# Low parts of the turned tokens: subtracted out of PSUM by VectorE, rounded values of three chunks by GpSimd

## Chip, cores and metric

The kernel runs on all 8 cores of one Trainium2 chip. Each core handles 256 of 2048 tokens as queries and reads all tokens as keys and values; the cores exchange nothing. The metric is the device time of the slowest core in microseconds.

## What is computed

One transformer block with modulated layer norms: attention with 16 heads of width 64, then a mixture of 8 experts of which each token takes two.

```python
h = _layernorm(x) * (1 + ca) + sa
qkv = h @ W_qkv                               # 16 heads, 64 wide
weights = softmax(q @ k.T / 8)                # over 2048 keys
x = x + ga * ((weights @ v) @ W_out)
h = _layernorm(x) * (1 + cb) + sb
top_w, top_i = top_k(h @ Wg, 2)               # 8 experts, two per token
y = (silu(h @ W1[e]) * (h @ W2[e])) @ W3[e]   # hidden width 256
x = x + gb * sum_over_the_two(softmax(top_w) * y)
```

## The kernel before

The weights of queries and keys are multiplied together per head, so that scores are taken directly between the modulated queries (q_high, q_low) and the normalised tokens z. Tokens are in 16 tiles of 128, four tiles to a chunk, four chunks. z_aug holds the normalised tokens by rows; zv_high and zv_low are its value form, and zt_high and zt_low its transposed form, the key form. Products are exact to more bits than one pass gives: each operand is split in a rounded part (high, an fp32r cast) and the remainder (low, the difference), and three matmuls are added: low by high, high by high, high by low.

**The start.** Ahead of the main loop TensorE fills PSUM banks in a fixed order, the keys of START_FILLS (L81), each with a bank number. `fill(name)` (L1132) gives the bank and waits for whoever took the bank's last content; START_TAKES (L83) is the order in which ScalarE takes the banks, counted by the semaphore act_took. z0 to z3 are the transposes of the four chunks of z_aug, low0 to low3 those of zv_low; bk0, m0, m1, q0 and q1 are key weights, query-key weights and queries. The four low fills run on the path zv_high (ScalarE, L680) to zv_low (GpSimd, L472), transposes (TensorE, turn_lows, L1217), zt_low (ScalarE, turned_lows, L672).

**The maxima.** For the softmax, `maximum(u)` on TensorE (L1277) multiplies one block of queries with one chunk of keys and VectorE reduces the bank to its maxima (L926). Unit u of the first eight takes block u % 2 and chunk u // 2, and waits for zt_high of its chunk. These eight rotate over the banks 4, 5 and 1, the later ones over 4 and 5, and each waits until the maximum before it in its bank has been reduced. After maximum 7, VectorE reduces the parts (L931); TensorE turns the result (turn_maxima, L1287), and VectorE writes its negative into row 0 of q_high (negative_rows, L942). The first L1407 matmul waits for that row (neg_ok); the first L1404 matmul needs q_low, VectorE's take_low (L885).

**The loop.** 64 steps of eight groups. A step has six score matmuls of 512 columns, or twelve of 256 (L1404, L1407, L1408), one exp and one cast on ScalarE, the low part on VectorE or GpSimd (L370), and two steps later the value matmuls (L1438, L1439, L1448). Maxima of coming groups are put between. Then follow output, second norm and experts.

The queue of each engine is written by hand in program order. Around the change, TensorE's is: q0, bk0, z1, maxima 0 and 1, z2, m0, maxima 2 and 3, z3, maximum 4, low0, maximum 5, low1, maximum 6, later modulation, maximum 7, m1, maximum 8, low2, maximum 9, q1, turning of the maxima, low3, loop.

Of the kernel before, what the change touches and what calls it, by code (L numbers as in the profile page):

```python
# [20 lines left out]
F32 = mybir.dt.float32  # L21
F32R = mybir.dt.float32r
ALU = mybir.AluOpType
# [56 lines left out]

START_FILLS = {"mods": 0, "bk_first": 4, "own": 2, "z0": 0, "m_first": 5, "q0": 7, "bk0": 0, "z1": 1, "z2": 2, "m0": 0, "z3": 3,  # L81
               "low0": 2, "low1": 3, "m1": 2, "low2": 3, "q1": 6, "low3": 7}
START_TAKES = ("mods", "bk_first", "own", "m_first", "z0", "q0", "bk0", "z1", "z2", "z3", "low0", "m0", "low1", "m1", "low2", "q1",  # L83
               "low3")

EARLY_UNITS = 2

START_AUX = (AUX, AUX + 1, START_FILLS["z1"])
# [8 lines left out]
def build_program():  # L97
# [21 lines left out]
    def sem(name):  # L119
        return ctx.enter_context(nc.semaphore(name))  # L120

    with ctx:
# [87 lines left out]
        max_ok = sem("max_ok")  # L210
        neg_ok = sem("neg_ok")
        row_in = sem("row_in")
        scored = sem("scored")
# [221 lines left out]
        def _(pool):  # L435
# [32 lines left out]
            def values_low(n):  # L468

                tiles = slice(4 * n, 4 * n + 4)  # L470
                pool.wait_ge(zv_high_ok, n + 1)
                pool.tensor_tensor(zv_low[:, tiles, :], z_aug[:, tiles, :], zv_high[:, tiles, :].bitcast(F32), ALU.subtract  # L472
                                   ).then_inc(zv_low_ok, 1)

            for n in range(KEY_CHUNKS):
                chunk_root(n)
            pool.wait_ge(normed["dve"], len(norm_tiles["dve"]))
            for n in range(KEY_CHUNKS):
                values_low(n)

# [137 lines left out]
        def _(act):  # L618
# [51 lines left out]

            def turned_lows(n):
                act.copy(zt_low[:, BANK * n:BANK * (n + 1)], filled_by(f"low{n}")).then_inc(act_took, 1)  # L672

            def values_high(n):

                for by, tiles in norm_tiles.items():
                    if any(t // 4 == n for t in tiles):
                        act.wait_ge(normed[by], len([t for t in tiles if t < 4 * (n + 1)]))
                act.wait_ge(consts, 6)
                act.copy(zv_high[:, 4 * n:4 * n + 4, :], z_aug[:, 4 * n:4 * n + 4, :]).then_inc(zv_high_ok, 1)  # L680

# [16 lines left out]
            start_queries(0)  # L698
            values_high(0)
            key_weights(slice(1, 4), filled_by("bk0")[:, 0:3 * P], act_took)  # L700
            turned_tokens(1)
            normalise(3)
            turned_tokens(2)
            values_high(1)
            act.wait_ge(consts, 1)
            act.wait_ge(silu_c_ok, 1)
            act.activation(c_wide[:, :], ones[:, :], ACT.Copy, scale=silu_c[:, 1:2]).then_inc(c_wide_ok, 1)
            values_high(2)
            turned_tokens(3)
            turned_lows(0)  # L710
            query_key_weights(slice(1, 2), filled_by("m0")[:, 0:2 * P], act_took)
            values_high(3)
            turned_lows(1)
            later_modulation()
            query_key_weights(slice(2, 4), filled_by("m1"), act_took)
            turned_lows(2)
            start_queries(1)
            turned_lows(3)

# [132 lines left out]
        def _(dve):  # L852
# [129 lines left out]
            def take_later(work):  # L982
# [8 lines left out]
                elif work[0] == "q":  # L991
# [3 lines left out]
                                      ).then_inc(later_dve, 1)  # L995

            for u in range(START_UNITS):
                maximum(u)
            maximum(START_UNITS)
# [131 lines left out]
        def _(pe):  # L1131
            def fill(name):  # L1132

                n = start_fills.index(name)
                before = [f for f in start_fills[:n] if START_FILLS[f] == START_FILLS[name]]
                if before:
                    pe.wait_ge(act_took, act_takes.index(before[-1]) + 1)
                    if before[-1] in dve_takes:
                        pe.wait_ge(dve_took, dve_takes.index(before[-1]) + 1)
                return start_bank(name)  # L1140
# [70 lines left out]

            def turn_lows(n):

                bank = fill(f"low{n}")
                pe.wait_ge(zv_low_ok, n + 1)
                for t in range(4 * n, 4 * n + 4):
                    ins = pe.transpose(bank[:, P * (t % 4):P * (t % 4 + 1)], zv_low[:, t, :].bitcast(F32), ident[:, :])  # L1217
                ins.then_inc(filled, 1)

            def turn_tokens(n):  # L1220
# [43 lines left out]
            def maximum(u):  # L1264

                g, b, c = unit_at(u)
                work = ("max", u)
                wait_aux(work)
                if u % UNITS_G == 0:
                    if g < 2:  # L1270
                        pe.wait_ge(act_took, act_takes.index(f"q{g}") + 1)
                    else:
                        pe.wait_ge(later_act, later_act_takes.index(("q", g)) + 1)
                if u < START_UNITS:
                    pe.wait_ge(act_took, act_takes.index(f"z{c}") + 1)
                col = g * BANK + b * P
                pe.matmul(aux_bank(work), q_high[:, col:col + P], zt_high[:, BANK * c:BANK * (c + 1)], start=True, stop=True  # L1277
                          ).then_inc(aux_filled, 1)
# [86 lines left out]
            maximum(4)  # L1365
            turn_lows(0)
            maximum(5)
            turn_lows(1)
            maximum(6)
# [4 lines left out]
            maximum(8)  # L1374
            turn_lows(2)
            maximum(9)
            pe.wait_ge(mods2_taken, 1)
            start_queries(1)
            turn_maxima(0)
            turn_lows(3)  # L1380

            def scores(s, n):
# [8 lines left out]
                if s < 2 and n == 0:  # L1391
                    pe.wait_ge(act_took, act_takes.index(("m0", "low2")[s]) + 1)
                elif n == 0:
                    pe.wait_ge(expd, s - 1)
                if 2 <= s < KEY_CHUNKS and n == 0:
                    pe.wait_ge(act_took, act_takes.index(f"low{s}") + 1)
                if g == 0 and n == 0 and t % (STEPS_G // 2) == 0:
# [22 lines left out]
            def values_high(s):  # L1420

                g, t = divmod(s, STEPS_G)
                if s == 0:
                    pe.wait_ge(act_took, len(act_takes))
                    pe.wait_ge(dve_took, len(dve_takes))
                    pe.wait_ge(zv_low_ok, KEY_CHUNKS)
                elif t == 0:

                    wait_taken([work for work in later if later_in[work] == g][-1])
                if g == GROUPS - 1 and t == STEPS_G // 2:  # L1430
                    pe.wait_ge(aux_taken, UNITS)
                    pe.wait_ge(neg_ok, len(turns))
                pe.wait_ge(high_ok, s + 1)
                for i, (n, at, tile) in enumerate(parts(s)):
# [17 lines left out]
            for s in range(STEPS):  # L1452
# [8 lines left out]
                for w in work[0:1]:  # L1461
                    aux_fill(w)
                if s == 0:
                    turn_lows(3)
                    for w in work[1:2]:
                        aux_fill(w)
                scores(s, 1)
# [147 lines left out]
```

## Time and profile before

| | us |
|---|---|
| median of 3 runs | 277.69 (277.49 to 307.2) |
| profiled execution | 277.72 |
| span of its slowest core (4) | 276.1 |
| spans of all cores | 274.9 to 276.1 |
| TensorE busy | 269.9 (98%) |
| VectorE, ScalarE, GpSimd busy | 204.8, 175.7, 96.9 |

The profile shows one execution of the slowest core. Times are microseconds from the start of its span. PE is TensorE's matmuls, PEld its weight loads, DVE is VectorE, ACT is ScalarE, POOL is GpSimd; L and a number is a line of the kernel. The profile's time of the execution is 1.6 us longer than the span, the part outside the first and last instruction. A timeline merges equal instructions that follow each other: the duration is from the first's start to the last's end, so the distance between two starts is what one costs its engine when it is kept busy.

### The profile page before, as it was taken

The page shows a single profiled execution, that of the slowest core. Times are in us where ns is not written, and L with a number is a line of the kernel's source. Part 1 is how long each engine was busy: PE and PEld are TensorE (multiplying, and loading weights), DVE is VectorE, ACT ScalarE, POOL GpSimd, SP SyncE. Part 2 cuts the span into 40 slices and gives each one's busy share as a digit, 9 for nine tenths or more (in the row PEclk, how much of TensorE's full clock was granted, in tenths as well). Part 3 has the DMA queues.
Part 4 walks back from the last instruction along what each step waited for, and adds up shares of the span by engine and source line. Part 5 has one row for each costly group of instructions (what it writes and reads, how often), then busy time and mean ns, then how long its engine had stood idle before and what let it go on. Part 6 is the DMA issues. An engine that isn't in the chain of part 4 may idle for free.

```text
span 276.1 us, 5289 instructions; the slowest of 8 cores (274.9 to 276.1 us)
## 1 busy us (share of the span) xinstructions
PE 269.9 (98%) x1503; PEld 233.0 (84%) x1503; DVE 204.8 (74%) x352; ACT 175.7 (64%) x221; POOL 96.9 (35%) x151
## 2 busy tenths in 40 slices
PE   7989999999999999999999999999999999999996
PEld 7768999998878888888888888888888889998886
DVE  4966967586868688868888899899978645475781
ACT  2595956467656766567656765666666777665761
POOL 6757395960020000000000699999600000024510
PEclk9999999999999999999999999999999999999999
DMA  6930000000000000000029100000000000000000
GB/s 148 291 80 0 2 0 2 1 0 2 0 0 4 0 0 4 0 0 2 0 108 311 42 0 0 2 0 1 4 0 0 1 2 0 2 0 4 0 1 21
DMA packets 3875, 7.17 MB, mean 26 GB/s; under 512 B 620, under 2 KB 2440, under 8 KB 3464
## 3 DMA queue, kind: packets, MB, share of 16 engines
q1 hardware_dynamic: 3560, 6.70, 8.6%
q8 instruction: 14, 0.23, 0.4%
q10 hardware_dynamic: 288, 0.13, 0.2%
q14 instruction: 13, 0.11, 0.1%
HBM read 6.69 MB, written 0.13 MB: 25 GB/s over the span
## 4 chain that ended last, share of the span: by engine, by line
PE 96%; ACT 1%; issue 1%; POOL 1%; ACTq 0%; POOLq 0%
PE psum L1407 11%; PE psum L1448 11%; PE psum L1404 11%; PE psum L1408 11%; PE psum L1438 11%; PE psum L1439 11%; PE psum L1277 10%; PE psum L1350 3%; PE psum L1146 3%; PE psum L1516 1%; PE psum L1519 1%; PE psum L1517 1%; PE psum L1535 1%; PE psum L1338 1%; PE psum L1173 1%; PE psum L1167 1%
## 5 line engine op out<-in xcount | busy, mean ns | idle before, releaser
L926 DVE TENSOR_REDUCE max_parts<-psum 128x1 f32<-128x512 f32 x128 | 87.0, 689 | 33.5 <-PE psum L1277 31.0
L767 ACT ACTIVATE probs<-psum 128x1024 f32<-128x1024 f32 x63 | 64.7, 1027 | 61.8 <-PE psum L1408 59.1
L370 DVE TENSOR_TENSOR p_low<-probs,p_high 128x1024 fp32r<-128x1024 f32 x58 | 74.7, 1287 | 10.3 <-ACT p_high L772 9.2
L772 ACT CAST p_high<-probs 128x1024 fp32r<-128x1024 f32 x63 | 66.2, 1051 | 8.8
L1404 PE MATMUL psum<-q_low,zt_high 128*128 128x512 f32 (+1 forms) x160 | 58.1, 363 | 0.0
L1407 PE MATMUL psum<-q_high,zt_high 128*128 128x512 f32 (+1 forms) x160 | 55.7, 348 | 0.0
L1408 PE MATMUL psum<-q_high,zt_low 128*128 128x512 f32 (+1 forms) x160 | 55.6, 348 | 0.0
L1438 PE MATMUL psum<-p_high,zv_high 128*128 128x512 f32 (+1 forms) x160 | 53.5, 347 | 0.0
L1439 PE MATMUL psum<-p_high,zv_low 128*128 128x512 f32 (+1 forms) x160 | 53.4, 347 | 0.0
L1277 PE MATMUL psum<-zt_high,q_high 128*128 128x512 f32 x128 | 51.3, 403 | 0.1
L1448 PE MATMUL psum<-p_low,zv_high 128*128 128x512 f32 (+1 forms) x160 | 40.5, 351 | 0.0
L1439 PEld LDWEIGHTS psum<-p_high,zv_low 128*128 128x128 f32 x160 | 30.2, 189 | 4.1
L1407 PEld LDWEIGHTS psum<-q_high,zt_high 128*128 128x128 f32 x160 | 30.2, 189 | 3.9 <-issue 0.2
L1408 PEld LDWEIGHTS psum<-q_high,zt_low 128*128 128x128 f32 x160 | 30.2, 189 | 3.9
L1438 PEld LDWEIGHTS psum<-p_high,zv_high 128*128 128x128 f32 x160 | 30.2, 189 | 3.9
L1404 PEld LDWEIGHTS psum<-q_low,zt_high 128*128 128x128 f32 x160 | 30.3, 189 | 3.3
L545 POOL TENSOR_TENSOR w<-w,gate_rows 128x256 f32<-128x256 f32 x8 | 7.7, 990 | 70.9 <-DMA w<-w_dram 70.9
L1448 PEld LDWEIGHTS psum<-p_low,zv_high 128*128 128x128 f32 x160 | 26.9, 189 | 4.3
L1277 PEld LDWEIGHTS psum<-zt_high,q_high 128*128 128x128 f32 x128 | 24.0, 188 | 4.8 <-issue 0.8
L558 POOL TENSOR_TENSOR w_low<-w,w_high 128x256 fp32r<-128x256 f32 x24 | 20.6, 862 | 0.0
L606 POOL TENSOR_TENSOR rstd<-newton,minus_half 128x1 f32<-128x1 f32 x2 | 2.1, 1060 | 48.8 <-DVE newton L1016 48.8
L554 POOL CAST w_high<-w 128x256 fp32r<-128x256 f32 x24 | 17.4, 729 | 0.1
(163 smaller groups left out, 311.7 us busy)
## 6 DMA issues: line engine op xcount, KB each, us to landing
w<-w_dram SPq DMA_DIRECT2D x3, 1024.0 KB, 10.3
x<-x_dram SPq DMA_DIRECT2D x4, 256.0 KB, 4.9
wv<-wv_dram SPq DMA_DIRECT2D x1, 512.0 KB, 9.0
wout_pairs<-wout_dram SPq DMA_DIRECT2D x2, 256.0 KB, 9.5
wmod<-wmod_dram SPq DMA_DIRECT2D x1, 256.0 KB, 6.6
wk<-wk_dram SPq DMA_DIRECT2D x1, 256.0 KB, 6.8
wq_t<-wq_t_dram SPq DMA_DIRECT2D x1, 256.0 KB, 7.5
wk<-wk_dram SPq DMA_DIRECT2D x1, 192.0 KB, 6.3
```

The source lines that it names most:

```text
L370: engine.tensor_tensor(p_low[:, s % SLOTS, :], probs[:, s % 2, :], p_high[:, s % SLOTS, :].bitcast(F32), ALU.subtract).then_inc(low_ok[by], 1)
L558: pool.tensor_tensor(low, w, high.bitcast(F32), ALU.subtract).then_inc(w_split, 1)
L767: act.activation(probs[:, s % 2, :], psum[:, SCORE + 2 * (s % 2):SCORE + 2 * (s % 2) + 2, :] .rearrange("p a n -> p (a n)"), ACT.Exp, scal ...
L772: act.copy(p_high[:, s % SLOTS, :], probs[:, s % 2, :]).then_inc(high_ok, 1)
L926: dve.tensor_reduce(max_parts[:, g % 2, n:n + 1], aux_bank(work), AX_X, ALU.max).then_inc(aux_taken, 1)
L1277: pe.matmul(aux_bank(work), q_high[:, col:col + P], zt_high[:, BANK * c:BANK * (c + 1)], start=True, stop=True).then_inc(aux_filled, 1)
L1404: pe.matmul(bank, zt_high[:, keys], step_queries(q_low, s), start=True, stop=False)
L1407: pe.matmul(bank, zt_high[:, keys], step_queries(q_high, s), start=False, stop=False)
L1408: ins = pe.matmul(bank, zt_low[:, keys], step_queries(q_high, s), start=False, stop=True)
L1438: pe.matmul(sums(s), zv_high[:, tile, :], high, start=(first_of_sums(s) and i == 0), stop=False)
L1439: pe.matmul(sums(s), zv_low[:, tile, :], high, start=False, stop=False)
L1448: ins = pe.matmul(sums(s), zv_high[:, tile, :], low, start=False, stop=(last_of_sums(s) and i == len(parts(s)) - 1))
```

## The change

- TensorE no longer transposes zv_low: the fills low0 to low3 are gone. VectorE makes zt_low instead, as the difference between the bank with the turned chunk (z0 to z3) and zt_high, right out of PSUM. It does so ahead of its maxima 0, 1, 4 and 6.
- TensorE may write over a bank of a turned chunk only when VectorE has taken its low part too (zt_low_ok): m0 after chunk 0, maximum 2 after chunk 1, m1 after chunk 2. Step 0 of the loop waits for the first low part, step 1 for all four.
- ScalarE no longer copies zt_low, and makes zv_high of chunk 0 only; GpSimd makes zv_high of chunks 1 to 3, each ahead of that chunk's zv_low.
- bk0 moves from bank 0 to bank 6, which nobody has used before it.
- The value matmuls wait for zv_low chunk by chunk rather than for all four at once.

```diff
-START_FILLS = {..., "bk0": 0, "z1": 1, "z2": 2, "m0": 0, "z3": 3,
-               "low0": 2, "low1": 3, "m1": 2, "low2": 3, "q1": 6, "low3": 7}
+START_FILLS = {..., "bk0": 6, "z1": 1, "z2": 2, "m0": 0, "z3": 3,
+               "m1": 2, "q1": 6}
+LOW_IN_FRONT = (0, 1, 4, 6)
...
 # gpsimd
+            def values_high(n):
+                tiles = slice(4 * n, 4 * n + 4)
+                pool.wait_ge(normed["act"], len([t for t in norm_tiles["act"] if t < 4 * (n + 1)]))
+                pool.wait_ge(zv_high_ok, n)
+                pool.tensor_copy(zv_high[:, tiles, :], z_aug[:, tiles, :]).then_inc(zv_high_ok, 1)
             pool.wait_ge(normed["dve"], len(norm_tiles["dve"]))
             for n in range(KEY_CHUNKS):
+                if n:
+                    values_high(n)
                 values_low(n)
...
 # scalar
-            def turned_lows(n):
-                act.copy(zt_low[:, BANK * n:BANK * (n + 1)], filled_by(f"low{n}")).then_inc(act_took, 1)
...
-            values_high(0)
+            values_high()
...
-            values_high(1)
-            values_high(2)
-            turned_lows(0)
-            values_high(3)
-            turned_lows(1)
-            turned_lows(2)
-            turned_lows(3)
...
 # vector
+            def tokens_low(n):
+                cols = slice(BANK * n, BANK * (n + 1))
+                dve.wait_ge(act_took, act_takes.index(f"z{n}") + 1)
+                dve.tensor_tensor(zt_low[:, cols], start_bank(f"z{n}"), zt_high[:, cols].bitcast(F32), ALU.subtract
+                                  ).then_inc(zt_low_ok, 1)
             for u in range(START_UNITS):
+                if u in LOW_IN_FRONT:
+                    tokens_low(LOW_IN_FRONT.index(u))
                 maximum(u)
...
 # tensor, fill(name)
+                    if before[-1][0] == "z":
+                        pe.wait_ge(zt_low_ok, int(before[-1][1:]) + 1)
...
 # tensor, maximum(u)
+                if u == len(START_AUX) - 1:
+                    pe.wait_ge(zt_low_ok, 2)
...
 # tensor, the start's order
-            turn_lows(0)
-            turn_lows(1)
-            turn_lows(2)
-            turn_lows(3)
...
 # tensor, scores(s, n)
-                    pe.wait_ge(act_took, act_takes.index(("m0", "low2")[s]) + 1)
+                    pe.wait_ge(act_took, act_takes.index("m1") + 1)
-                if 2 <= s < KEY_CHUNKS and n == 0:
-                    pe.wait_ge(act_took, act_takes.index(f"low{s}") + 1)
+                if g == 0 and n == 0 and t < STEPS_G // 2:
+                    pe.wait_ge(zt_low_ok, (1, KEY_CHUNKS)[s > 0])
...
 # tensor, values_high(s)
-                    pe.wait_ge(zv_low_ok, KEY_CHUNKS)
+                if g == 0 and t < STEPS_G // 2:
+                    pe.wait_ge(zv_low_ok, t + 1)
```

## Rows read from the trace of the kernel before

**Rows 1.** The page: TensorE's busy tenths in 40 slices of the span

```profile
PE   7989999999999999999999999999999999999996
```

**Rows 2.** Stretch: busy PE, PEld, DVE, ACT, POOL (count), granted clock, DMA share, GB/s

```profile
25.40:50.00 24.60, 24.57 (x180) 23.01 (x179) 18.50 (x29) 16.20 (x21) 14.93 (x10) 1.00 0.01 1
```

**Rows 3.** Timeline of TensorE, 12.9 to 26 us: start, duration, line, work, idle before

```profile
12.99 1.10 PE L1179 MATMUL psum<-a_own,qk 128*128 128x256 f32 x4 [0.16 <-ACT qk L639]
14.35 0.91 PE L1167 MATMUL psum<-cmat_k,wk 128*128 128x128 f32 x6 [0.25 <-ACT zt_high L669]
15.09 0.60 PE L1228 MATMUL psum<-ident,z_aug 128*128 128x128 f32 x4
15.44 0.72 PE L1277 MATMUL psum<-zt_high,q_high 128*128 128x512 f32 x2
...
18.62 0.60 PE L1217 MATMUL psum<-ident,zv_low 128*128 128x128 f32 x4
18.97 0.48 PE L1277 MATMUL psum<-zt_high,q_high 128*128 128x512 f32 x1
20.24 0.63 PE L1217 MATMUL psum<-ident,zv_low 128*128 128x128 f32 x4 [0.79 <-POOL zv_low L472]
20.63 0.48 PE L1277 MATMUL psum<-zt_high,q_high 128*128 128x512 f32 x1
...
21.75 0.48 PE L1277 MATMUL psum<-zt_high,q_high 128*128 128x512 f32 x1
...
23.52 0.48 PE L1277 MATMUL psum<-zt_high,q_high 128*128 128x512 f32 x1
23.84 1.02 PE L1179 MATMUL psum<-a_own,qk 128*128 128x256 f32 x4
24.70 0.38 PE L1287 MATMUL psum<-ident,max_q 128*1 128x128 f32 x2
...
25.42 0.36 PE L1404 MATMUL psum<-q_low,zt_high 128*128 128x256 f32 x1
25.82 0.36 PE L1407 MATMUL psum<-q_high,zt_high 128*128 128x256 f32 x1
```

**Rows 4.** Timeline of ScalarE, 14.6 to 16.9 us

```profile
14.67 0.62 ACT L680 CAST zv_high<-z_aug 128x512 fp32r<-128x512 f32 x1
15.34 0.96 ACT L634 COPY bk_pairs<-psum 64x384 f32<-64x384 f32 x2
16.33 0.59 ACT L669 CAST zt_high<-psum 128x512 fp32r<-128x512 f32 x1
```

**Rows 5.** Timeline of VectorE, 16 to 36 us

```profile
16.03 1.29 DVE L926 TENSOR_REDUCE max_parts<-psum 128x1 f32<-128x512 f32 x2 [1.18 <-PE psum L1277]
...
22.34 0.69 DVE L926 TENSOR_REDUCE max_parts<-psum 128x1 f32<-128x512 f32 x1 [0.44 <-PE psum L1277]
...
23.44 0.69 DVE L926 TENSOR_REDUCE max_parts<-psum 128x1 f32<-128x512 f32 x1
24.04 0.74 DVE L885 TENSOR_TENSOR q_low<-psum,q_high 128x256 fp32r<-128x256 f32 x2
25.26 0.41 DVE L942 TENSOR_SCALAR q_high<-psum 1x256 fp32r<-1x256 f32 x1 [0.47 <-PE psum L1287]
...
27.60 0.68 DVE L885 TENSOR_TENSOR q_low<-psum,q_high 128x512 fp32r<-128x512 f32 x1
28.20 1.39 DVE L926 TENSOR_REDUCE max_parts<-psum 128x1 f32<-128x512 f32 x2
...
35.51 0.68 DVE L994 TENSOR_TENSOR q_low<-psum,q_high 128x512 fp32r<-128x512 f32 x1
```

**Rows 6.** Timeline of GpSimd, 18 to 36 us

```profile
18.82 3.86 POOL L472 TENSOR_TENSOR zv_low<-z_aug,zv_high 128x512 fp32r<-128x512 f32 x3 [2.11 <-ACT zv_high L680]
...
23.91 0.61 POOL L495 CAST qk_high<-qk 128x512 fp32r<-128x512 f32 x1
...
35.50 2.41 POOL L370 TENSOR_TENSOR p_low<-probs,p_high 128x1024 fp32r<-128x1024 f32 x1
```

More of the change, by code:

```diff
@@ L78 @@
 CONST_WOUT = CONST_RANK + 2
-START_FILLS = {"mods": 0, "bk_first": 4, "own": 2, "z0": 0, "m_first": 5, "q0": 7, "bk0": 0, "z1": 1, "z2": 2, "m0": 0, "z3": 3,
-               "low0": 2, "low1": 3, "m1": 2, "low2": 3, "q1": 6, "low3": 7}
-START_TAKES = ("mods", "bk_first", "own", "m_first", "z0", "q0", "bk0", "z1", "z2", "z3", "low0", "m0", "low1", "m1", "low2", "q1",
-               "low3")
+START_FILLS = {"mods": 0, "bk_first": 4, "own": 2, "z0": 0, "m_first": 5, "q0": 7, "bk0": 6, "z1": 1, "z2": 2, "m0": 0, "z3": 3,
+               "m1": 2, "q1": 6}
+START_TAKES = ("mods", "bk_first", "own", "m_first", "z0", "q0", "bk0", "z1", "z2", "z3", "m0", "m1", "q1")
 EARLY_UNITS = 2
+LOW_IN_FRONT = (0, 1, 4, 6)
 START_AUX = (AUX, AUX + 1, START_FILLS["z1"])
@@ L211, in build_program @@
         neg_ok = sem("neg_ok")
+        zt_low_ok = sem("zt_low_ok")
         row_in = sem("row_in")
@@ L669, in turned_tokens, with values_high @@
                 act.copy(zt_high[:, BANK * n:BANK * (n + 1)], filled_by(f"z{n}")).then_inc(act_took, 1)
-            def turned_lows(n):
-                act.copy(zt_low[:, BANK * n:BANK * (n + 1)], filled_by(f"low{n}")).then_inc(act_took, 1)
-            def values_high(n):
+            def values_high():
                 for by, tiles in norm_tiles.items():
-                    if any(t // 4 == n for t in tiles):
-                        act.wait_ge(normed[by], len([t for t in tiles if t < 4 * (n + 1)]))
+                    if any(t < 4 for t in tiles):
+                        act.wait_ge(normed[by], len([t for t in tiles if t < 4]))
                 act.wait_ge(consts, 6)
-                act.copy(zv_high[:, 4 * n:4 * n + 4, :], z_aug[:, 4 * n:4 * n + 4, :]).then_inc(zv_high_ok, 1)
+                act.copy(zv_high[:, 0:4, :], z_aug[:, 0:4, :]).then_inc(zv_high_ok, 1)
             def later_modulation():
@@ L1210, in _ @@
             ins.then_inc(filled, 1)
[L1212 to L1218, printed above, removed]
             def turn_tokens(n):
@@ L1462, in _ @@
                     aux_fill(w)
[L1463 to L1466, printed above, removed]
                 scores(s, 1)
```

## The prediction

> **What bounds the kernel now.** I read the busy tenths first. The PE row stands at 9 in every slice but the first, the third and the last [rows 1], and between 25.40 and 50.00 us TensorE is busy for 24.57 of 24.60 us at a granted clock of 1.00 [rows 2]. The reader is to see there that from 25.4 us on TensorE works without a pause, so that whatever happens on the other engines in the loop costs nothing, and that this change, which touches only the work ahead of the loop and two waits in it, can move the end only by moving the moment at which TensorE's loop gets going. That moment is 25.82 us, the first L1407 matmul of step 0, 0.40 us behind the first L1404 matmul at 25.42, which is only 0.36 us long [rows 3].
>
> Next I read the timelines of the stretch from 13 to 26 us, engine by engine. TensorE still has pauses here: 0.25 us ahead of the bk0 matmuls (14.35) and 0.79 us ahead of the second group of low transposes (20.24), for GpSimd's zv_low [rows 3]. Behind that pause TensorE is what everything follows to 25.42.
>
> **What is taken away.** TensorE loses four groups of four transposes (turn_lows). The first runs from 18.62 to the next start at 18.97 [rows 3]: 0.35 us; four of them are 1.4 us. With the 0.79 us pause in front of the second, 2.2 us is the most that can come off TensorE's front. ScalarE loses four zt_low casts, shaped as its zt_high casts, and three zv_high casts: seven instructions of about 0.6 us [rows 4], some 4 us of its time, none of which TensorE waited for behind 20.24.
>
> **What is added.** VectorE gets four subtractions, 128x512, one operand in PSUM and one in SBUF. The trace has exactly that instruction: L885 for q_low(1) takes 0.68 us, and the next instruction starts 0.60 us behind it [rows 5]. Reductions of a 128x512 bank stand 0.60 apart too (two in 1.29, one alone 0.69) [rows 5]. So four lows cost VectorE 2.4 us, and the question is how much of them lies in its gaps. GpSimd gets three casts 128x512, of which its qk_high cast is one: 0.61 us [rows 6]. Its four zv_low stay 1.29 us each (three in 3.86) [rows 6]. Low 0 follows zv_high(0), which ends at 14.67 + 0.62 = 15.29 [rows 4], at about 15.4; then come three times cast and low with about 0.1 us for each handoff, 15.4 + 1.29 + 3 x (0.61 + 1.29 + 0.2) = 23.0, against 18.82 + 3.86 = 22.68 before. Behind them stand own_high and the split of qk, first wanted by TensorE well inside the loop, and the zv_low themselves, now waited for chunk by chunk from step 2 on (31.5 us): covered by 8 us. Without that cover it would cost the 0.3 us.
>
> **The new front, worked out.** bk0 goes to bank 6 and waits no longer for z0. The q0 matmuls start at 12.99 and a set of the same kind gives way after 0.86 us (23.84 to 24.70), so bk0 starts at 13.85, z1 at 13.85 + 0.74 = 14.59, and maximum 0 at 14.59 + 0.35 = 14.94, just when q_high is ready [rows 3]. On ScalarE bk_pairs used to wait for bk0; now it follows zv_high at its own pace, 14.67 + 0.52 = 15.19 rather than 15.34, and zt_high(1) moves with it from 16.33 to 16.17 and ends at 16.76 [rows 4].
>
> From here VectorE sets the pace. Low 0 lies in its idle time of 1.18 us ahead of 16.03, from 14.85 to 15.53, with maximum 0 right behind it [rows 5]; then low 1 stands ahead of maximum 1 and waits for zt_high(1): it starts at 16.86. Behind it in the queue stand all further maxima, and TensorE waits for it too, since maximum 2 takes bank 1 only after low 1. Low 1 ends at 17.54 and maximum 1 starts at 17.46. TensorE starts maximum 2 at 17.74 (0.2 us for the semaphore and the weights; the rows show 0.15 for the wait at 25.82, which I take as the lower bound, and 0.25 at 14.35 as the upper). Its matmul takes 0.48 us as at 18.97 [rows 3], and with 0.1 us VectorE starts at 18.32, having stood for 0.26 us. Then it runs back to back at 0.60: maximum 3 at 18.92, low 2 at 19.52, maximum 4 at 20.12, maximum 5 at 20.72, low 3 at 21.32, maximum 6 at 21.92, maximum 7 at 22.52 to 23.21. TensorE supplies these in time: maximum 3, z3, maxima 4 and 5 by about 19.4, maximum 6 when zt_high(3) is there (19.9), maximum 7 some 1.1 us behind it (20.63 to 21.75 before, over the same later modulation) [rows 3], all before VectorE asks. But after that the direction turns: maximum 8 needs the bank of maximum 6, maximum 9 that of maximum 7. Maximum 9 therefore starts at 23.21 + 0.2 = 23.41 (23.52 before), q1 at 23.41 + 0.32 = 23.73 (23.84), the turning of the maxima at 23.73 + 0.86 = 24.59 (24.70), and scores at once behind, at 24.93 rather than 25.42 [rows 3]. That 0.49 us is mostly no gain, because L1407 waits for the negative row: 0.56 us after the turning's start (24.70 to 25.26), 0.41 us long, 0.15 us to TensorE [rows 3, 5]. 24.59 + 0.56 + 0.41 + 0.15 = 25.71. VectorE must have q_low behind it by then: maximum 8 follows the end of maximum 7 by 0.41 us as before (22.34 + 0.69 to 23.44), at 23.62, q_low 0.60 later at 24.22 to 24.96 [rows 5], before 25.15; it holds, by 0.2 us.
>
> **The sum.** 25.71 against 25.82: 0.11 us earlier. Of the 2.2 us taken from TensorE about 2.1 come back as its waits for VectorE. From step 0 on the order of the work is the same. The profiled execution took 277.72 us around a span of 276.1, next to the 277.69 median; 277.72 - 0.11 = 277.6.
>
> The bounds: if the four lows lay wholly in VectorE's gaps, the whole 2.2 us would come off, 275.5. If a low took what GpSimd takes for a difference of that width, 1.29 us [rows 6] and not 0.60, the three behind zt_high(1) would add 3 x 0.69 = 2.1 and give 277.6 + 2.1 = 279.7. I stay with 0.60, because it is the same form of instruction and not a neighbour. The handoffs of 0.15 to 0.25 us enter twice, which is 0.1 us either way.
>
> **Where VectorE and GpSimd meet.** The new subtractions fall in the time in which GpSimd is busy without a pause. The trace has one such meeting: q_low(2), 128x512, started at 35.51 on VectorE, one hundredth of a us behind a GpSimd subtraction of 2.41 us, and took 0.68 us, as the one at 27.60 did with GpSimd idle [rows 5, 6]. The Trainium skill (SBUF — State Buffer, Who interferes with whom) says that a VectorE instruction with two SBUF inputs is blocked for the whole of a GpSimd instruction that reads SBUF; the new ones have one of their inputs in PSUM, so by that rule they go free, and the trace agrees.
>
> **The rivals.**
> 1. VectorE is in the way less than I think (16 in 100). For it: VectorE still has idle time in front of single rows up to 25.26 (0.44, 0.47) [rows 5]. Against it: low 1 in front of maximum 1 spoils the gap at 16 us by waiting in it. If two of the lows cost nothing and TensorE's part follows, 1.2 us more, 276.4; 275.5 at the end.
> 2. Slower: VectorE's chain from zt_high(1) to maximum 7 comes out longer (16 in 100). It decides at 0.11 us: three lows at 0.64 instead of 0.60, or one handoff 0.1 us longer. Likely prices are 0.5 to 1 us, 278.5; with the blocked lows of the bound above 279.7, against which the meeting at 35.51 speaks.
> 3. The granted clock falls (4 in 100). TensorE's longest pause becomes about 0.6 to 0.8 us (ahead of maximum 2 and of maximum 8), no longer than the 0.79 us at 20.24 that left the clock at 1.00 [rows 2, 3], but there are more of them and less work between. At 1.2 instead of 2.4 GHz a 5 us piece of the loop takes 10: 282.7.
> The Trainium skill (TensorE: Matmul & The Clock Gate, What's actually happening) has the chip put an idle TensorE back to half rate; here it would have to come from pauses no longer than one that did nothing.
> 4. The change is even (64 in 100): my forecast, 277.6, in its own range 277.1 to 278.1.
>
> **How the numbers follow.** 276.6 to 278.6 leaves out rival 3, the far half of rival 1 and the far part of rival 2, less than 2 in 10. Over 2% is over 5.5 us, about what a measurement of this kernel can tell from no change; nothing in the bounds reaches it on the fast side (1 in 100 left for what I don't see), and on the slow side only rival 3 with a longer stretch (2 in 100). Within 2%: 97.
>
> **What would show it.** Right: the first L1407 at 25.5 to 25.9; VectorE without a gap from 18.3 to 23.2; TensorE idle ahead of maximum 2 and of maximum 8 for VectorE; PE work ahead of the loop 1.4 us less. Wrong: the lows at other than 0.68 us; L1407 earlier than 25.0 (rival 1) or later than 26.3 (rival 2); a PEclk under 1.00; or a new pause inside the loop, which would make the reasoning from the front alone fail.

## The result, and the profile after

The changed kernel takes 278.24 us (median of 22 runs), the kernel before 277.73 beside it: a ratio of 1.0014 [1.0008, 1.002]. That is some 0.4 us slower by the ratio (0.5 by the medians), where 0.1 us faster was forecast: inside the range given, 276.6 to 278.6, and on the other side of no change. A few executions, of either kernel, show a lower granted clock on one die and take 297 to 315 us; ratios, spans and the time outside the span leave them out.

The profiled execution took 278.41 us around a longest span of 275.9. Before, 277.72 stood around 276.1. So the body became shorter and the execution longer. First three lines of the page of before, then the page after:

```profile
PE 269.9 (98%) x1503; PEld 233.0 (84%) x1503; DVE 204.8 (74%) x352; ACT 175.7 (64%) x221; POOL 96.9 (35%) x151
...
q8 instruction: 14, 0.23, 0.4%
...
q14 instruction: 13, 0.11, 0.1%
```

```profile
span 275.9 us, 5254 instructions; the slowest of 8 cores (274.6 to 275.9 us)
...
PE 268.8 (97%) x1487; PEld 231.4 (84%) x1487; DVE 205.8 (75%) x356; ACT 172.1 (62%) x214; POOL 97.5 (35%) x154
...
PE   7988999999999999999999999999999999999996
...
q8 instruction: 13, 0.21, 0.3%
...
q14 instruction: 12, 0.10, 0.1%
```

TensorE has 16 matmuls and their 16 weight loads less (x1487 against x1503), its slices are as full as in [rows 1] but for one in the front (8 for 9), and the queues q8 and q14, which bring instructions, show one packet less each inside the span (13 and 12; 14 and 13 before). The experiments below move q8 with TensorE's stream of instructions and q14 with ScalarE's. The loop, as in [rows 2]: a stretch, then busy PE, PEld, DVE, ACT, POOL, granted clock, DMA share, GB/s.

```profile
25.40:50.00 24.60, 24.20 (x177) 22.93 (x178) 18.56 (x30) 15.59 (x20) 15.10 (x10) 1.00 0.01 1
50.00:270.00 220.00, 219.87 (x1171) 188.02 (x1170) 166.99 (x258) 144.21 (x165) 63.31 (x93) 1.00 0.05 15
```

The clock stayed at 1.00, the upper level of 2.4 GHz. The 0.40 us that are missing in the first stretch are the tail of one wait at its edge, ahead of 25.80. From 50 us on TensorE is busy for 219.87 of 220.00.

The front on TensorE, for [rows 3] (start, duration, line, work, idle before; the q0 matmuls start 0.12 us later than in the profile of before, at 13.11, so 0.12 is to be taken from each number when the two are compared):

```profile
13.11 1.10 PE L1191 MATMUL psum<-a_own,qk 128*128 128x256 f32 x4 [0.17 <-ACT qk L650]
14.05 0.83 PE L1179 MATMUL psum<-cmat_k,wk 128*128 128x128 f32 x6
...
17.82 0.70 PE L1283 MATMUL psum<-zt_high,q_high 128*128 128x512 f32 x2 [0.74 <-DVE zt_low L1002]
...
22.81 1.07 PE L1283 MATMUL psum<-zt_high,q_high 128*128 128x512 f32 x2 [0.25 <-DVE max_parts L927]
23.75 1.10 PE L1191 MATMUL psum<-a_own,qk 128*128 128x256 f32 x4
24.68 0.38 PE L1293 MATMUL psum<-ident,max_q 128*1 128x128 f32 x2
24.82 0.36 PE L1406 MATMUL psum<-q_low,zt_high 128*128 128x256 f32 x1
25.80 0.35 PE L1409 MATMUL psum<-q_high,zt_high 128*128 128x256 f32 x1 [0.62 <-DVE q_high L943]
```

And VectorE, for [rows 5]:

```profile
14.31 0.69 DVE L1002 TENSOR_TENSOR zt_low<-psum,zt_high 128x512 fp32r<-128x512 f32 x1 [0.19 <-ACT zt_high L680]
15.71 0.69 DVE L927 TENSOR_REDUCE max_parts<-psum 128x1 f32<-128x512 f32 x1 [0.71 <-PE psum L1283]
16.98 0.69 DVE L1002 TENSOR_TENSOR zt_low<-psum,zt_high 128x512 fp32r<-128x512 f32 x1 [0.58 <-ACT zt_high L680]
17.59 2.09 DVE L927 TENSOR_REDUCE max_parts<-psum 128x1 f32<-128x512 f32 x3
19.60 0.68 DVE L1002 TENSOR_TENSOR zt_low<-psum,zt_high 128x512 fp32r<-128x512 f32 x1
20.20 1.27 DVE L927 TENSOR_REDUCE max_parts<-psum 128x1 f32<-128x512 f32 x2
21.39 0.68 DVE L1002 TENSOR_TENSOR zt_low<-psum,zt_high 128x512 fp32r<-128x512 f32 x1
21.99 1.27 DVE L927 TENSOR_REDUCE max_parts<-psum 128x1 f32<-128x512 f32 x2
```

The lows take 0.68 to 0.69 us, VectorE works from 16.98 to 23.26 with hardly a gap, and TensorE waits for it in the places forecast: 0.74 us ahead of maximum 2, 0.25 us ahead of maximum 8 (where 0.6 to 0.8 were expected) and 0.62 us for the negative row ahead of the first high part. The first high part of the scores (L1407 before, L1409 after) starts at 25.80 − 0.12 = 25.68, where 25.71 was forecast. As a median over all eight cores it stands 12.70 us behind the q0 matmuls, and stood 12.82 before: 0.12 us gained, 0.11 forecast. The mean of the longest span fell with it, from 276.07 to 275.89 us. (For the 22 executions of before in this measurement only the times are on record; its spans here and below are those of 32 executions taken beside the first experiments, with the same median, 277.73.)

What rose is the rest of the execution, its time less its longest span. Before it lay between 1.57 and 1.68 us in all 32 executions (mean 1.63); after it lies between 1.59 and 2.57 (mean 2.21), in 18 of 22 runs at 2.11 or more. The means add up: −0.18 for the span, +0.58 outside it, +0.40 together.

To see what is there, the DMA view has to be asked for a stretch that reaches beyond the last instruction. Core 7 after, 275 to 279 us (its span ends at 275.9; 40 slices of 0.1 us, the busy share of the DMA engines in tenths, then the queues with packets, MB, share):

```profile
DMA  6200000000000000000200000070000000000000
...
q1 hardware_dynamic: 45, 0.03, 2.4%
q8 instruction: 1, 0.02, 2.0%
q14 instruction: 1, 0.01, 0.5%
```

Core 3, the same stretch; its span ends at 274.6:

```profile
DMA  0000003000000000000000000000000000000000
...
q14 instruction: 1, 0.01, 0.8%
```

Behind the last instruction of core 7 two more packets of instructions arrive: 8 KB for ScalarE (q14) at about 277.0, and 16 KB for TensorE (q8) at about 277.7, 1.8 us behind the end. On core 3 only ScalarE's is late; TensorE's last came at about 268.6, 6.0 us ahead of the end. Core 0 is as core 7, the other five are as core 3. In the kernel before nothing comes behind the end on core 4, and TensorE's last packet came at about 269.5, 6.6 us ahead of it. So the theory for the experiments was: a late fetch of instructions, which the shorter stream has moved behind the last instruction, prolongs the execution. The rivals: the span of some core and not this fetch makes it; or ScalarE's late fetch does, which stands behind the end on every core.

### The profile page after: what moved, and what is told of

It reads as the page before. It is cut to its first block, busy times and chain, and to the rows that moved or that the text cites. A ratio compares the mean times of both kernels' runs of the same rounds, so it can differ in the third digit from the quotient of the medians.

```text
span 275.9 us, 5254 instructions; the slowest of 8 cores (274.6 to 275.9 us)
## 1 busy us (share of the span) xinstructions
PE 268.8 (97%) x1487; PEld 231.4 (84%) x1487; DVE 205.8 (75%) x356; ACT 172.1 (62%) x214; POOL 97.5 (35%) x154
## 4 chain that ended last, share of the span: by engine, by line
PE 95%; issue 2%; DVE 1%; ACT 1%; POOL 0%; DVEq 0%; ACTq 0%; POOLq 0%
PE psum L1409 11%; PE psum L1451 11%; PE psum L1410 11%; PE psum L1406 11%; PE psum L1441 11%; PE psum L1442 11%; PE psum L1283 11%; PE psum L1356 3%; PE psum L1158 3%; PE psum L1518 1%; PE psum L1515 1%; PE psum L1516 1%; PE psum L1534 1%; PE psum L1344 1%; PE psum L1179 1%
## 5 line engine op out<-in xcount | busy, mean ns | idle before, releaser
L372 DVE TENSOR_TENSOR p_low<-probs,p_high 128x1024 fp32r<-128x1024 f32 x58 | 73.4, 1266 | 10.4 <-ACT p_high L773 9.3
L1409 PE MATMUL psum<-q_high,zt_high 128*128 128x512 f32 (+1 forms) x160 | 55.7, 348 | 0.6 <-DVE q_high L943 0.6
L1409 PEld LDWEIGHTS psum<-q_high,zt_high 128*128 128x128 f32 x160 | 30.2, 189 | 4.5 <-issue 0.8
L569 POOL TENSOR_TENSOR w_low<-w,w_high 128x256 fp32r<-128x256 f32 x24 | 22.6, 944 | 0.0
L617 POOL TENSOR_TENSOR rstd<-newton,minus_half 128x1 f32<-128x1 f32 x2 | 1.2, 578 | 48.6 <-DVE newton L1026 48.6
L565 POOL CAST w_high<-w 128x256 fp32r<-128x256 f32 x24 | 15.5, 648 | 0.1
```

Of the source, the lines that this page charges most:

```text
L372: engine.tensor_tensor(p_low[:, s % SLOTS, :], probs[:, s % 2, :], p_high[:, s % SLOTS, :].bitcast(F32), ALU.subtract).then_inc(low_ok[by], 1)
L569: pool.tensor_tensor(low, w, high.bitcast(F32), ALU.subtract).then_inc(w_split, 1)
L1409: pe.matmul(bank, zt_high[:, keys], step_queries(q_high, s), start=False, stop=False)
```

## The experiments

All kernels here compute the whole result. The idle matmuls that some leave out stand there to keep TensorE busy ahead of the loop, and nothing uses what they compute. "Outside" is the time of an execution less its longest span. A ratio is to the kernel before in the same measurement.

**The changed kernel again, and ScalarE alone.** The first is the changed kernel unaltered. The second puts 20 waits that are already fulfilled into ScalarE's loop. The third does the reverse to the kernel before: 109 such waits, so that ScalarE's fetch falls behind the end there.

```diff
 # scalar, each step of the loop from step 10 on, until 20 (in the kernel before: 109, three a step)
+                    act.wait_ge(consts, 1)
```

> The changed kernel once more, beside the kernel before on the same chip. In its first trace the span was 275.9 us (before 276.1) but the execution took 278.41 us, so 2.5 us lay outside the span where before had 1.6. Theory 1 (instruction fetch at the end): the last transfer of ScalarE's instruction queue again falls about 1 us behind the last instruction of the span on every core (before: 12 us ahead of it), and the ratio is again 1.001 to 1.002. Theory 2 (the launch only happened to be uneven in that measurement): the ratio comes out at 0.999 to 1.000 and what lies outside the span is 1.6 us as before.

> The changed kernel with 20 waits on ScalarE for a semaphore that has long been reached, one in each of the steps 10 to 29, so that ScalarE has as many instructions as before again; nothing else is different, and the order of work is the same. Theory 1 (instruction fetch at the end): ScalarE's last fetch moves back to some 12 us ahead of the end, and what lies outside the span falls, by up to 0.7 us if ScalarE's fetch is the one that costs; ratio to before about 0.999 to 1.000. If TensorE's fetch at the end (seen on cores 0 and 7 only) is what costs, ratio stays at 1.001 to 1.002. Theory 2 (the time is lost in the body, or by the extra semaphore): no change against the changed kernel, 1.001 to 1.002.

> The kernel before, with 109 waits for a semaphore long reached on ScalarE, three in each step from step 10 on, which puts ScalarE's last instruction fetch where the changed kernel has it, behind the end; the rest is the kernel before. ScalarE idles for over 60 us in the loop, so the waits themselves should cost nothing. Theory 1 with ScalarE's fetch as the cost: 0.4 to 0.7 us slower than before, ratio 1.0015 to 1.0025, with the same span. Theory 1 with TensorE's fetch as the cost, or theory 2 (body, semaphore): ratio 1.000.

The changed kernel again: 277.93 us, ratio 1.0008 [0.9999, 1.0017], outside 1.61 to 2.39, and in the profiled execution (278.36) TensorE's packet late on cores 1, 5 and 6. By the ratio alone the repeat is not clear of no change; the long time outside the span is there again in 7 of 10. With 20 waits on ScalarE: 277.66, 1.0001 [0.9992, 1.0009], outside from 1.59 to 2.49 in two clusters (6 runs up to 1.71, 5 from 1.99 on). That ratio is near the one expected if ScalarE's fetch were the cost (0.999 to 1.000). But in its profiled execution ScalarE's last packet is back at 12.5 us ahead of the end, and 5 of 11 executions still have the long rest, so the long rest does not need it. In that execution TensorE's packet is late on no core, with the stream of TensorE that the changed kernel has, and outside are 1.6 us. The third decides. Core 3 of it, 275 to 279 us, its span ending at 275.8:

```profile
DMA  5100000000000000000001000000000000000000
...
q14 instruction: 1, 0.01, 0.5%
```

ScalarE's packet arrives 1.3 us behind the end here, and 1.0 us behind it on the other cores (1.0 to 1.3 in the changed kernel), and the time is 277.79 us, ratio 1.0001 [0.9992, 1.001], with 1.59 to 1.68 outside in every run, as in the kernel before. ScalarE's late fetch costs nothing.

**TensorE's stream made longer.** Forty fulfilled waits behind TensorE's last matmul, in the changed kernel with the 20 of ScalarE and without them.

```diff
 # tensor, behind the last matmul
             through_w3(3)
+            for _ in range(40):
+                pe.wait_ge(consts, 3)
```

> As the kernel with 20 more waits on ScalarE, and 40 waits of the same kind on TensorE behind its last matmul, where it has nothing to do for over 2 us before the program ends. Theory 1 (instruction fetch at the end): no core has a transfer of TensorE's or ScalarE's instruction queue behind its last instruction, 1.6 us outside the span, and the ratio to before is that of the front alone, 0.1 us faster as worked out: 0.9993 to 1.0000. Theory 2 (body or semaphore): 1.001 to 1.002 as without the waits. If 40 waits take more than TensorE's idle time there, the span grows and the ratio too.

> The changed kernel with only the 40 waits on TensorE behind its last matmul; ScalarE is as in the change, and its last fetch falls behind the end. Theory 1, now that TensorE's fetch is the suspect (ScalarE's fetch behind the end cost nothing in the kernel before with 109 waits: 1.6 us outside the span in every run): no TensorE fetch behind the end on any core, 1.5 to 1.6 us outside the span in every run, ratio to before 0.9985 to 0.9998. Rival (both queues must be clear, or it is something else of the change): still 2.1 to 2.5 us in a good part of the runs, ratio 1.000 to 1.001.

277.42 us, 0.9989 [0.998, 0.9998], and without ScalarE's waits 277.34 us, 0.9984 [0.9975, 0.9992]. Outside: 1.50 to 1.58 and 1.49 to 1.59, in all 22 runs. Both ratios lie a little below what was expected (0.9993 and 0.9985 at the least). Forty instructions more, and the kernel is 0.6 us faster than the repeat without them (277.93) and 0.9 us faster than the first measurement (278.24), with a span that moved by 0.1 us at most (means 275.94 and 275.76, against 275.89). Core 5 of the second, first 268 to 275 us, then 275 to 279 us; its span ends at 275.8:

```profile
DMA  0000000000000000000000000300000000000397
...
q8 instruction: 1, 0.02, 0.9%
```

```profile
DMA  2000000000000000002000000000000000000000
...
q14 instruction: 1, 0.01, 0.7%
```

TensorE's packet is back inside the span, at 272.4, while ScalarE's is late as before. On all eight cores of both kernels TensorE's packet lies inside the span. The 0.1 us that the rest is now shorter than in the kernel before (1.55 against 1.64 beside it) was not looked into; it stands in every kernel with waits behind TensorE's end (1.49 to 1.59), so 0.1 of what the 40 waits took from the rest may be their own doing and not the packet's.

**TensorE's stream made shorter still.** The changed kernel with the third number of IDLE_WORK at 0. It is used twice, so that two groups of idle matmuls go, 12 matmuls and 12 weight loads (x1475 against x1487): 24 instructions less, where the expectation counts 12.

```diff
-IDLE_BANKS, IDLE_WORK = (START_FILLS["z3"], START_FILLS["q1"]), (14, 4, 2)
+IDLE_BANKS, IDLE_WORK = (START_FILLS["z3"], START_FILLS["q1"]), (14, 4, 0)
```

> The changed kernel with six of the idle matmuls ahead of the start left out (third number of IDLE_WORK 0 rather than 2; they compute nothing that is used), which makes TensorE's stream some 12 instructions shorter still. Theory 1 (TensorE's fetch near the end): the fetch falls behind the end on nearly every core, 2.1 to 2.5 us outside the span in nearly every run, ratio 1.0015 to 1.0025, although less work is done. Rival: as the changed kernel, 1.0005 to 1.0015, with 1.6 us in some runs. If the granted clock falls early without the idle matmuls, it shows below 1.00 in the first stretch.

277.50 us, 0.9994 [0.9985, 1.0003]. The ratio expected was missed and its two parts explain why. Outside grew as the theory has it, to 1.83 to 2.83 in all 11 runs, with the late packet on four cores (0, 2, 4, 7). But the span fell by 0.7, to a mean of 275.22 (by 0.5 against 275.76 with the 40 waits): the idle matmuls had been holding the front up themselves, and the q0 matmuls start some 0.6 us earlier without them. This run also tells whose time it is. The profiled execution took 277.17 us. Its longest span is core 5's, 275.0, with no packet of TensorE behind it; core 4's is 274.7:

```profile
core 4: 274.7 us, clock 1.000
core 5: 275.0 us, clock 0.999
```

Core 4, 275 to 278 us, 40 slices of 0.075 us:

```profile
DMA  0000000004000000000080000000000000000000
...
q8 instruction: 1, 0.02, 2.0%
q14 instruction: 1, 0.01, 1.0%
```

With core 5 and the usual 1.6 the execution would be 276.6. With core 4 and its late packet it is 274.7 + 2.47 = 277.17. The same sum gives 275.9 + 2.51 for core 7 of the changed kernel and 275.8 + 2.56 for core 5 of its repeat. A core with the late packet takes about 2.5 us behind its last instruction, the others 1.6: 0.9 us. These are three executions. Two others of this kernel have 2.64 and 2.83 us outside, more than the sum gives, and no trace of them was kept.

All 14 profiled executions of this document agree with that. TensorE's packet is late in three of them (the changed kernel, its repeat and this kernel), with 2.5, 2.4 and 2.1 us outside. In the other eleven it is late on no core, with 1.5 to 1.7 us outside. Ten of these eleven have a stream for TensorE that is 9 to 40 instructions longer than the changed kernel's; the eleventh, with ScalarE's 20 waits, has the same stream.

**What sets the front.** Two edits, one for VectorE's chain and one for GpSimd alone. The first, with the 40 waits of above, moves low 3 behind maximum 8; the second is the kernel before with nothing but the three zv_high on GpSimd.

```diff
 # the changed kernel + 40 waits
-LOW_IN_FRONT = (0, 1, 4, 6)
+LOW_IN_FRONT = (0, 1, 4, 8)
 # vector, behind the last maximum of the front
+            tokens_low(3)
```

```diff
 # the kernel before; gpsimd
             for n in range(KEY_CHUNKS):
+                if n:
+                    tiles = slice(4 * n, 4 * n + 4)
+                    pool.wait_ge(normed["act"], ...)
+                    pool.wait_ge(zv_high_ok, n)
+                    pool.tensor_copy(zv_high[:, tiles, :], z_aug[:, tiles, :]).then_inc(zv_high_ok, 1)
                 values_low(n)
 # scalar, each at its own place
-            values_high(1)
...
-            values_high(2)
...
-            values_high(3)
```

> The changed kernel with the fourth low part behind maximum 8 instead of ahead of maximum 6, and the 40 waits on TensorE at the end. It tests that VectorE's chain of lows and maxima sets the front. If it does: maxima 6 and 7 end 0.5 to 0.6 us earlier, VectorE's own queue then holds q_low back, and the first L1409 matmul comes 0.2 to 0.3 us earlier than with the 40 waits alone (ratio to it 0.999). If TensorE or ScalarE set the front: no change. If step 1 waits for the fourth low part: a new pause of TensorE ahead of step 1.

> The kernel before with only one part of the change: GpSimd makes zv_high of chunks 1 to 3, each ahead of its zv_low; the low parts of the tokens still go through TensorE and ScalarE. TensorE then has its old number of instructions. By the trace of before, zv_low of chunk 1 would end at 15.4 + 1.29 + 0.1 + 0.61 + 0.1 + 1.29 = 18.8 instead of 20.1, so TensorE's pause of 0.79 us ahead of the second low group goes, and everything behind follows, since TensorE sets the front there: L1407 at about 25.0 instead of 25.8, execution 276.9, ratio 0.997. Rival: another wait takes its place (GpSimd's later lows, the bank of z3 or VectorE), gain under 0.3 us, ratio 0.999 to 1.000.

Low 3 later: 276.96 us, 0.9971 [0.996, 0.9983] (0.9987 of the kernel with the 40 waits alone), and 12.18 us from the q0 matmuls to the first high part (12.71 without the move), 0.52 us less where 0.2 to 0.3 were expected. VectorE's chain sets the front, and low 3 was in its way for nearly its whole 0.60 us. Its VectorE in that stretch, core 3:

```profile
20.13 2.47 DVE L927 TENSOR_REDUCE max_parts<-psum 128x1 f32<-128x512 f32 x4
...
23.42 0.68 DVE L1002 TENSOR_TENSOR zt_low<-psum,zt_high 128x512 fp32r<-128x512 f32 x1
24.01 0.74 DVE L886 TENSOR_TENSOR q_low<-psum,q_high 128x256 fp32r<-128x256 f32 x2
24.68 0.40 DVE L943 TENSOR_SCALAR q_high<-psum 1x256 fp32r<-1x256 f32 x1
```

The four maxima now run without a low between them, and low 3 lies in VectorE's time ahead of q_low.

GpSimd alone: 276.86 us, 0.9967 [0.9954, 0.9979], with 1.60 to 1.68 outside. This is the more telling one: 0.85 us less in the front (11.97 against 12.82). GpSimd first, then TensorE, core 7 (q0 at 13.05):

```profile
16.71 0.61 POOL L483 CAST zv_high<-z_aug 128x512 fp32r<-128x512 f32 x1
17.47 1.28 POOL L472 TENSOR_TENSOR zv_low<-z_aug,zv_high 128x512 fp32r<-128x512 f32 x1
18.70 0.60 POOL L483 CAST zv_high<-z_aug 128x512 fp32r<-128x512 f32 x1
```

```profile
13.05 1.10 PE L1181 MATMUL psum<-a_own,qk 128*128 128x256 f32 x4 [0.16 <-ACT qk L644]
...
19.02 0.48 PE L1279 MATMUL psum<-zt_high,q_high 128*128 128x512 f32 x1
19.44 0.63 PE L1219 MATMUL psum<-ident,zv_low 128*128 128x128 f32 x4
19.83 0.48 PE L1279 MATMUL psum<-zt_high,q_high 128*128 128x512 f32 x1
...
24.63 0.36 PE L1406 MATMUL psum<-q_low,zt_high 128*128 128x256 f32 x1
25.02 0.36 PE L1409 MATMUL psum<-q_high,zt_high 128*128 128x256 f32 x1
```

In the kernel before, GpSimd stood idle for 2.11 us for ScalarE's zv_high and only then began the low part of chunk 1, at 18.82 [rows 6]. With a cast of its own it begins that part at 17.47 and ends it at 18.75, where it ended at about 20.11 before, and the 0.79 us pause of TensorE at 20.24 [rows 3] is gone. TensorE keeps all its transposes and has the high scores at 25.02. The edit also frees ScalarE of three casts, but TensorE's two pauses for ScalarE in the front, 0.16 and 0.25 us, stayed as they were; the one for GpSimd is the one that went.

**The lows alone, and combinations.** The changed kernel with zv_high given back to ScalarE (40 waits behind TensorE's end); then GpSimd's part alone without the two groups of idle matmuls; the same with bk0 in bank 6; and low 3 later without the idle matmuls (34 waits).

```diff
 # the lows alone: the changed kernel + 40 waits; gpsimd
-                if n:
-                    values_high(n)
                 values_low(n)
 # scalar, at their old places
+            values_high(1)
+            values_high(2)
+            values_high(3)
```

```diff
 # GpSimd alone + these two: the shortest kernel
-START_FILLS = {..., "bk0": 0, ...}
+START_FILLS = {..., "bk0": 6, ...}
-IDLE_BANKS, IDLE_WORK = (START_FILLS["z3"], START_FILLS["q1"]), (14, 4, 2)
+IDLE_BANKS, IDLE_WORK = (START_FILLS["z3"], START_FILLS["q1"]), (14, 4, 0)
```

> The changed kernel with ScalarE making zv_high of chunks 1 to 3 again, as before, and the 40 waits on TensorE at the end. It asks what the move to GpSimd is worth once VectorE makes the low parts. If VectorE's chain sets the front, nothing: 12.7 us from the q0 matmuls to the first high score, as with the waits alone, ratio to before 0.998 to 0.999. If ScalarE, with three casts of half a us more, becomes late with zt_high(3) or m0: 0.3 to 1 us more.

> GpSimd's zv_high alone on the kernel before (execution 276.86 us, 12.0 us from q0 to the first high score), and the six idle matmuls of the third number of IDLE_WORK left out, which compute nothing that is used. On the changed kernel leaving them out brought q0 forward by some 0.5 us on average and pushed TensorE's last fetch behind the end. Here TensorE keeps 21 instructions more than there, and its last fetch should stay some 6 us ahead of the end: 1.6 us outside the span in every run, span 0.5 us shorter, execution about 276.3, ratio 0.995. Rival (12 instructions fewer are enough to bring the late fetch): 2.1 to 2.5 us outside, 276.9 or more.

> The same with bk0 in bank 6, as in the change. In the changed kernel zt_high(1) came 0.15 us earlier by it. TensorE has no pause between there and the first score in this kernel, so 0.1 to 0.25 us less from q0 to the first high score: 11.8 us, ratio 0.994 to 0.995. If the pause of TensorE ahead of z3 (for ScalarE's normalised tiles) absorbs it: as without.

> The best form of the changed kernel found so far (fourth low part behind maximum 8) without the six idle matmuls and with 34 waits on TensorE behind its last matmul, so that the stream is 22 instructions longer than in the changed kernel. 12.2 us from q0 to the first high score, q0 about 0.5 us earlier, no late TensorE fetch, 1.5 to 1.6 us outside the span: execution about 276.5, ratio 0.9955. If the waits are not enough: 2.1 us or more outside in some runs.

| kernel | us | ratio to before | longest span, mean | outside | q0 to high scores |
|---|---|---|---|---|---|
| before (32 executions) | 277.73 | | 276.07 | 1.57 to 1.68 | 12.82 |
| changed | 278.24 | 1.0014 [1.0008, 1.002] | 275.89 | 1.59 to 2.57 | 12.70 |
| changed + 40 waits | 277.34 | 0.9984 [0.9975, 0.9992] | 275.76 | 1.49 to 1.59 | 12.71 |
| lows alone + 40 waits | 277.44 | 0.9991 [0.9982, 1.0] | 275.90 | 1.50 to 1.58 | 12.70 |
| GpSimd alone | 276.86 | 0.9967 [0.9954, 0.9979] | 275.20 | 1.60 to 1.68 | 11.97 |
| low 3 later, idle out | 276.18 | 0.9944 [0.993, 0.9958] | 274.62 | 1.53 to 1.58 | 12.18 |
| GpSimd alone, idle out | 276.00 | 0.9939 [0.9926, 0.9952] | 274.48 | 1.55 to 1.62 | 11.97 |
| the same, bk0 in bank 6 | 275.83 | 0.9929 [0.9916, 0.9942] | 274.16 | 1.59 to 1.68 | 11.81 |

The lows alone need the same 12.70 us as the whole change: beside them GpSimd's part is worth nothing. Both parts take the same 0.79 us pause away, GpSimd's by having the low part ready, VectorE's by having nobody wait for it; what the second adds is 2.4 us on VectorE. GpSimd's part alone gives 0.85 us. The idle matmuls out give 0.8 to 0.9 us more (276.86 to 276.00, 276.96 to 276.18), with the clock still between 0.999 and 1.000 on every core. As they are 24 instructions, TensorE's stream is 9 longer than the changed kernel's in the GpSimd kernels without them (33 − 24) and 10 longer with low 3 later (34 − 24), not 21 and 22 as the expectations have it; TensorE's packet is late on no core of the three. bk0 in bank 6 adds 0.16 us in the front (11.97 to 11.81); in the ratio it is 0.9929 against 0.9939, with intervals that overlap. The last kernel is 1.9 us faster than the kernel before and 2.4 faster than the changed one.

## Why the prediction was wrong, by its own steps

- **The bound** held for the span only. From 26 us on TensorE is without a pause, and what is gained in the front comes off the span: 0.12 us in the front, 0.18 in the mean span. But the prediction says that the change "can move the end only by moving the moment at which TensorE's loop gets going". That is so for the last instruction, and not for the end of the execution.
- **What TensorE loses and VectorE gets** held: 16 transposes gone, four lows of 0.68 to 0.69 us, 0.60 in a chain. The bound in which a low takes GpSimd's 1.29 us falls.
- **The chain to 25.71**, each measured number with 0.12 taken off: bk0 13.85 forecast, 13.93 measured; zt_high(1) 16.17, 16.17; low 1 16.86, 16.86; maximum 2 17.74, 17.70; end of maximum 7 23.21, 23.14; q1 23.73, 23.63; L1404 24.93, 24.70; L1407 25.71, 25.68. The largest error of these, 0.23 at L1404, is one that the forecast itself called mostly no gain, since L1407 waits for the negative row anyway. Low 0 was further off, forecast at 14.85 and measured at 14.19, but VectorE was idle on both sides of it.
- **VectorE beside GpSimd.** Low 0 ran with GpSimd idle (14.31, 0.69 us), low 2 and low 3 beside GpSimd's subtractions (0.68 each), low 1 beside its cast (0.69). The Trainium skill (SBUF — State Buffer, Who interferes with whom) has an instruction of VectorE with at most one input in SBUF not contend with GpSimd, outside the modes that use both ports; the trace agrees.
- **The sum** is the step that failed. It reads "277.72 − 0.11 = 277.6", with the profiled execution's 277.72 "around a span of 276.1". So it took the 1.6 us around the span as a constant that the change can't touch, and gave no reason. The change takes 33 instructions from TensorE's stream (16 transposes with their 16 weight loads, and one wait), and with that the last 16 KB packet of q8 falls behind the last instruction on some cores. There the rest is 2.5 us: 277.72 − 0.12 + 0.9 = 278.5 for a run whose deciding core has it, 278.41 measured. As this is so in most runs but not in all, the mean rest rose by 0.58 and not by 0.9. The runs with 40 waits at TensorE's end show it from the other side: with the packet back inside, the same front gives 0.9984, which is −0.44 us, of which 0.33 are span (276.09 to 275.76) and 0.1 outside; with ScalarE's waits as well 0.9989, of which 0.14 are span (276.07 to 275.94) and 0.1 outside. So the mean span itself is known to some 0.1 to 0.2 us.
- **The rivals.** None of the four was it. 1 (VectorE less in the way) and 2 (a longer chain) missed, as did 3 (the clock, at 1.00 from 25 to 270 us and as a mean of every core); 4, the forecast, had the body right and the time wrong. "A new pause inside the loop" was not what made the reasoning from the front fail; a pause behind the end did.
- **GpSimd's part** was costed as a load of 0.3 us under cover. Its last low ended at 22.75 − 0.12 = 22.63, where 23.0 was forecast and 22.68 measured before, so there was no load to cover. What the prediction did not ask is what the part is worth without the other one: 0.85 us. The row was there, the 2.11 us that GpSimd stood for ScalarE's zv_high ahead of 18.82 [rows 6], right in front of the pause it then caused [rows 3]. This did not move the forecast of the change, only of what is best.

**Left open.** Why the packet is late on two cores (0 and 7) in one execution, on three others (1, 5 and 6) in another and on none in a third (ScalarE's 20 waits), with the same stream of TensorE. The Trainium skill (Runtime: NRT & Kernel Launch, Instruction fetch mechanics) has the sequencer fetch the next 16 KiB block, 256 instructions, while it executes the current one, so that crossing a block is mostly hidden. The trace agrees with the size for TensorE (16 KB in a packet, 14 of them), while ScalarE's packets are 8 KB. It agrees with the hiding in the loop, where TensorE is busy for 219.87 of 220.00 us while its stream comes in. The same section has a taken branch to a block that isn't at hand wait for its fetch; that this is what happens behind the last instruction is a reading that no run here tested. What is shown is that TensorE's packet behind the end and the 0.9 us come and go together, as the length of its stream is changed.

## What to carry to other kernels

Compare the time of the execution with its longest span, before and after, in every execution: if the difference between them moves, the cause is not in the body, and no engine's row inside the span will show it. A change that shortens an engine's stream of instructions can push its last fetch behind the end; look at the instruction queues in a stretch that reaches some microseconds past the last instruction, and test by adding fulfilled waits at the end of that engine. And if two parts of a change remove the same pause, price each alone: here the cheap one was worth 0.85 us, and together with the dear one nothing.

## What was not expected of the hardware

- A packet of 16 KB for TensorE that comes 1.8 us behind a core's last instruction makes the execution end 0.9 us later (2.5 us behind that core's span rather than 1.6). One of 8 KB for ScalarE, 1.0 to 1.3 us behind the end on all cores, costs nothing in the kernel before: 1.59 to 1.68 us outside in all runs.
- Forty waits more on TensorE made a kernel faster, from 278.24 (ratio 1.0014; repeated 277.93, 1.0008) to 277.34 (0.9984).
- Without two groups of idle matmuls ahead of the loop TensorE's clock was still granted at 0.999 or 1.000 on all cores, and the span 0.5 to 0.8 us shorter.
